# K projected and stored one batch further ahead, with a third K buffer in memory

**Profiler page.** How to read it: one execution, slowest core, us unless ns; L and a number is a source line. 1 busy time by engine, 2 the same in 40 slices (tenths; PEclk the granted TensorE clock), 3 DMA queues, 4 the chain that set the end, 5 groups by cost and what they waited for, 6 DMA issues and landing times.

```text
span 324.7 us, 6423 instructions
## 1 busy us (share of the span) xinstructions
PE 239.8 (74%) x2262; PEld 190.4 (59%) x2262; DVE 196.1 (60%) x548; ACT 142.9 (44%) x326; POOL 135.5 (42%) x147
## 2 busy tenths in 40 slices
PE   0297458955798979969796896866617999999960
PEld 0186235744777768767674675643515888888740
DVE  4857356641365855747757477287872556655576
ACT  1255202834265765456644455343503455545310
POOL 8972300400163653626537217302027377774200
PEclk9999957997599997989979699798755999999995
DMA  6607999799469492974917922130003232340053
GB/s 148 188 34 186 166 200 138 156 200 243 60 185 192 118 220 53 240 117 128 222 25 208 182 89 97 27 110 1 13 1 97 51 97 83 84 102 19 18 184 104
DMA packets 41063, 38.86 MB, mean 120 GB/s; under 512 B 4363, under 2 KB 37143, under 8 KB 41032
## 3 DMA queue, kind: packets, MB, share of 16 engines
q1 hardware_dynamic: 39112, 34.19, 48.7%
q0 software_dynamic: 1920, 4.27, 4.7%
HBM read 29.50 MB, written 9.92 MB: 121 GB/s over the span
## 4 chain that ended last, share of the span: by engine, by line
PE 43%; DVE 20%; DMA 19%; SPq 7%; issue 5%; POOL 3%; ACT 2%; POOLq 0%; ACTq 0%; DVEq 0%
PE bank L1216 12%; DMA kst<-k_parts 7%; DMA k_parts<-kp 5%; PE bank L898 5%; PE bank L1239 4%; DMA q_parts<-qp 3%; PE bank L927 3%; DVE negm L1347 3%; SPq L478 3%; DMA x_all<-in_x_dram 3%; PE bank L952 3%; SPq L463 3%; PE bank L944 2%; PE bank L975 2%; PE bank L1243 2%
## 5 line engine op out<-in xcount | busy, mean ns | idle before, releaser
L1347 DVE TENSOR_REDUCE negm<-bank 100x1 f32<-100x361 f32 x128 | 63.0, 528 | 55.0 <-PE bank L927 54.8
L738 ACT ACTIVATE probs<-bank 128x400 f32<-128x400 f32 x96 | 45.6, 510 | 19.4 <-PE bank L944 18.1
L927 PE MATMUL bank<-kst,qst 115*100 115x361 bf16 x128 | 38.3, 352 | 20.6 <-DMA kst<-k_parts 7.6
L619 POOL TENSOR_TENSOR kr<-kf,kp 128x361 f32<-128x361 f32 x16 | 14.0, 873 | 79.4 <-ACT kp L714 79.4
L944 PE MATMUL bank<-qst,kst 115*128 115x100 bf16 x384 | 32.7, 215 | 3.0 <-ACT qst L730 2.7
L1216 PE MATMUL bank<-w_experts,xTb 128*128 x120 | 33.4, 417 | 0.4 <-issue 0.4
L663 POOL DMA_INDIRECT xg<-xn_rows,row_in x20 | 21.5, 1077 | 22.7 <-DVE row_in L1566 16.9
L927 PEld LDWEIGHTS bank<-kst,qst 115*100 115x100 bf16 x128 | 15.6, 137 | 26.0 <-issue 18.1
L944 PEld LDWEIGHTS bank<-qst,kst 115*128 115x128 bf16 x384 | 23.7, 101 | 11.8 <-ACT qst L730 4.3
L898 PE MATMUL bank<-ct_part,wkv_part 128*128 128x362 f32 x96 | 26.7, 440 | 4.6 <-DVE wkv_part L1397 3.8
L1573 DVE TENSOR_TENSOR hid<-bank,sil 128x256 f32<-128x256 f32 (+1 forms) x28 | 11.9, 425 | 25.6 <-ACT sil L778 25.4
(11 more groups left out here) (180 smaller groups left out, 474.0 us busy)
## 6 DMA issues: line engine op xcount, KB each, us to landing
kst<-k_parts SPq DMA_DIRECT2D x32, 270.8 KB, 6.9
w_experts_raw<-in_L_ffn_w_dram SPq DMA_DIRECT2D x24, 256.0 KB, 3.8
k_parts<-kp SPq DMA_DIRECT2D x16, 270.8 KB, 3.2
qst<-q_parts SPq DMA_DIRECT2D x14, 200.0 KB, 7.0
cx<-in_ctx_dram SPq DMA_DIRECT2D x8, 256.0 KB, 4.7
yb<-expert_rows SPq DMA_DIRECT2D x8, 200.0 KB
kst<-k_parts SPq DMA_DIRECT2D x16, 90.2 KB, 7.9
q_parts<-qp SPq DMA_DIRECT2D x4, 300.0 KB, 5.4
```

The lines of the kernel that those rows point to most:

```text
L619: gp.tensor_tensor(kr[:, m, :], kf[:, m, :], kp[:, m, 0, :], ALU.subtract).then_inc(s_gp, 1)
L738: act.activation(probs[g % 2][:, c, :], s_bank[c][:, 0:GQ], ACT.Exp, scale=SCALE).then_inc(s_exp, 1)
L927: pe.matmul(bank[banks[h]][0:SQ, 0:SK], queries(b, 0, ROWS, h), kst[b.odd][0:ROWS, h, 0:SK], start=True, stop=True).then_inc(s_m_mm, 1)
L1347: ve.tensor_reduce(negm[:, h:h + 1, 0], bank[banks[h]][0:SQ, 0:SK], AX_X, ALU.max, negate=True).then_inc(s_m_rd, 1)
```

**Old kernel.**

| | before |
|---|---|
| median of 3 runs | 330.32 us |
| the profiled execution, its own time | 326.48 us |
| its span | 324.7 us |
| TensorE matmul busy | 239.8 us (74%) |
| TensorE weight load busy | 190.4 us (59%) |
| VectorE busy | 196.1 us (60%) |
| ScalarE busy | 142.9 us (44%) |
| GpSimd busy | 135.5 us (42%) |
| moved by the transfer engines | 38.86 MB |
| mean granted TensorE clock | 0.883 |

**Reference program.**

```python
# x: (8, 100, 256), ctx_1024: (8, 361, 256)
x = x + xattn(layernorm(x), ctx_1024, Wq, bq, Wk, bk, Wv, bv, Wo, bo)
x = x + ffn(layernorm(x), router_w, expert_bias, w1, w2, w3, sw1, sw2, sw3)

def xattn(x1, x2, ...):
    Q, K, V = split_heads(x1 @ Wq + bq), split_heads(x2 @ Wk + bk), split_heads(x2 @ Wv + bv)
    scores = einsum('bhqd,bhkd->bhqk', Q, K) / sqrt(16)
    attn = softmax(scores, axis=-1)
    return merge_heads(einsum('bhqk,bhkd->bhqd', attn, V)) @ Wo + bo
```

**Patch.** K of batch i+3, not of batch i+2, is projected, evacuated, split and stored in iteration i. The K parts in memory get a third buffer. The prelude does K of batch 2 as well, and loads the context of batch 2 before the first K stores; the context of batch i+4 is loaded in iteration i. V keeps its distance of two batches, also in iteration B-3, which before computed none. SyncE now issues the first half of the stack, the K stores of the batch after it, the weights, and the second half of the stack.

```diff
-        k_dram = [nc.dram_tensor(f"k_parts{i}", ...) for i in range(2)]
+        k_dram = [nc.dram_tensor(f"k_parts{i}", ...) for i in range(3)]
...
+            load_ctx(at(2))
             sp.wait_ge(s_kones, 6)
             store_k(at(0), 0)
...
             stack_k(at(0), 1)
-            load_ctx(at(2))
             store_k(at(1), 0)
             store_k(at(1), 1)
             stack_k(at(1), 0)
             stack_k(at(1), 1)
+            store_k(at(2), 0)
+            store_k(at(2), 1)
             for m in range(KC):
                 store_q(1, m)
+            load_ctx(at(3))
 
             def iteration(i, weights):
                 if i.n == 0:
                     stack_q_parts(1)
-                store_k(i.plus(2), 0)
+                if i.n + 4 < B:
+                    load_ctx(i.plus(4))
+                stack_k(i.plus(2), 0)
                 if i.n + 3 < B:
-                    load_ctx(i.plus(3))
-                store_k(i.plus(2), 1)
+                    for m in range(KC):
+                        store_k(i.plus(3), m)
                 load_weights(weights)
-                stack_k(i.plus(2), 0)
                 stack_k(i.plus(2), 1)
...
             query(1)
+            ctx_hi(at(2))
+            for m in range(KC):
+                evacuate_k(at(2), m)
             def iteration(i, project=True, maxima=True, before=True):
                 if project:
-                    ctx_hi(i.plus(2))
+                    ctx_hi(i.plus(3))
...
                     if g == 0 and project:
                         for m in range(KC):
-                            evacuate_k(i.plus(2), m)
+                            evacuate_k(i.plus(3), m)
...
             def project_k(b, m):
                 if m == 0:
                     pe.wait_ge(s_ct_lo, KC * (b.n + 1))
-                wait_count(pe, s_v_ev, 2 * b.n - 1 + m)
+                wait_count(pe, s_v_ev, 1 + m if b.n == 1 else 2 * b.n - 3 + m)
+                if b.n == 2:
+                    pe.wait_ge(s_k_ev, KC + m + 1)
...
                     if t == 0:
-                        pe.wait_ge(s_k_ev, KC * (b.n + 1))
+                        pe.wait_ge(s_k_ev, KC * min(b.n + 2, B) if b.n else KC)
...
             query(1)
+            ctx_transposes(at(2))
+            for m in range(KC):
+                project_k(at(2), m)
             project_v(at(1), [0])
...
                 if project:
-                    ctx_transposes(i.plus(2))
+                    ctx_transposes(i.plus(3))
...
                         if project:
-                            project_k(i.plus(2), 0)
+                            project_k(i.plus(3), 0)
...
-            iteration(at(B - 3), ahead=0)
-            iteration(at(B - 2), project=False, ahead=1)
+            iteration(at(B - 3), project=False)
+            iteration(at(B - 2), project=False, ahead=0)
```

More of the change, by code:

```diff
@@ L259, in xattn_ffn @@
         y_dram = nc.dram_tensor("expert_rows", [NT * TOPK, D], F32, kind="Internal").ap()
-        k_dram = [nc.dram_tensor(f"k_parts{i}", [KC, HM, HD, PARTS, SK], BF16, kind="Internal").ap() for i in range(2)]
+        k_dram = [nc.dram_tensor(f"k_parts{i}", [KC, HM, HD, PARTS, SK], BF16, kind="Internal").ap() for i in range(3)]
         bank = [ctx.enter_context(nc.psum_tensor(f"bank{i}", [P, BANK], F32)) for i in range(8)]
@@ L451, in store_k @@
                 sp.wait_ge(s_kp, KC * b.n + m + 1)
-                sp.dma_start(k_dram[b.odd][m].rearrange("h d k t -> (h d) k t"), kp[:, m, :, :]).then_inc(d_k[m], 16)
+                sp.dma_start(k_dram[b.n % 3][m].rearrange("h d k t -> (h d) k t"), kp[:, m, :, :]).then_inc(d_k[m], 16)
             def stack_k(b, m):
@@ L463, in stack_k @@
                     sp.dma_start(kst[b.odd][first:first + parts * HD, m * HM:(m + 1) * HM, 0:SK],
-                                 k_dram[b.odd][m][:, :, 0:parts, :].rearrange("h d k t -> (d k) h t")
+                                 k_dram[b.n % 3][m][:, :, 0:parts, :].rearrange("h d k t -> (d k) h t")
                                  ).then_inc(d_kst[b.odd][m], 16)
@@ L638, in cut_weights @@
                 ins.then_inc(s_w, 1)
[L640 to L643, removed]
+            for n in range(5):
+                split_k(at(n))
             cut_weights(E, KC * 2 + 1)
-            split_k(at(4))
+            split_k(at(5))
             cut_weights(0, KC * 3 + 1)
-            split_k(at(5))
+            split_k(at(6))
             rstd_of(3, LN2[0])
             cut_weights(1, KC * 4 + 1)
-            split_k(at(6))
+            split_k(at(7))
             cut_weights(2, KC * 5 + 1)
-            split_k(at(7))
             rstd_of(4, LN2[1])
@@ L815, in _ @@
             query(1)
+            ctx_hi(at(2))
+            for m in range(KC):
+                evacuate_k(at(2), m)
             def iteration(i, project=True, maxima=True, before=True):
                 if project:
-                    ctx_hi(i.plus(2))
-                if not project and maxima:
+                    ctx_hi(i.plus(3))
+                if i.n == B - 2:
                     xn2_hi(0)
@@ L823, in iteration @@
                     evacuate_sums(i.plus(-1))
-                if project:
+                if maxima:
                     evacuate_v(i.plus(1))
-                if not maxima:
-                    evacuate_v(i)
                 for g in range(G):
@@ L831, in iteration @@
                         for m in range(KC):
-                            evacuate_k(i.plus(2), m)
[L833 to L837, removed]
+                            evacuate_k(i.plus(3), m)
+                    if g == 0 and i.n == B - 2:
+                        logits_transposed(0)
+                    if g == 0 and not maxima:
+                        xn2_hi(1)
                     if g == 1 and before:
@@ L848, in _ @@
             act.activation(rw_part[0][:, :, :], rw_sb[:, :, :], ACT.Copy).then_inc(s_rw_hi, 1)
-            for n in range(1, B - 2):
+            for n in range(1, B - 3):
                 iteration(at(n))
+            iteration(at(B - 3), project=False)
             iteration(at(B - 2), project=False)
@@ L884, in ctx_transposes @@
                 pe.wait_ge(d_cx[b.odd], 32 * (b.pair + 1))
-                wait_count(pe, s_m_rd, H * (b.n - 1))
+                wait_count(pe, s_m_rd, H * (b.n - 2))
                 for c in range(KC):
@@ L1085, in maximum @@
                         if maxima and max_banks[h] not in max_banks[:h] and max_banks[h] == 7:
-                            pe.wait_ge(s_k_ev, KC * (i.n + 3) if project else KC * B)
+                            if project:
+                                pe.wait_ge(s_k_ev, KC * (i.n + 4))
+                            else:
+                                pe.wait_ge(s_v_ev, 2 * (i.n + 2))
                         if maxima:
@@ L1096, in iteration @@
                         if project:
-                            pe.wait_ge(s_ct_lo, KC * (i.n + 3))
-                        if not project and maxima:
+                            pe.wait_ge(s_ct_lo, KC * (i.n + 4))
+                        if i.n == B - 2:
                             pe.wait_ge(s_x2_lo, 1)
@@ L1104, in iteration @@
                         if project:
-                            project_k(i.plus(2), 0)
-                        elif maxima:
+                            project_k(i.plus(3), 0)
+                        elif i.n == B - 2:
                             pe.wait_ge(s_rw_lo, 1)
+                            pe.wait_ge(s_v_ev, 2 * B)
                             logits_of(0)
-                        else:
+                        elif not maxima:
                             xn2_transposes(1)
@@ L1112, in iteration @@
                         if project:
-                            project_k(i.plus(2), 1)
+                            project_k(i.plus(3), 1)
                         maximum(3)
@@ L1125, in iteration @@
                     if g == 1 and before:
-                        if not project and maxima:
+                        if i.n == B - 2:
                             pe.wait_ge(s_lt, 1)
-                        transpose_heads(i.plus(-1), (s_k_ev, KC * (i.n + 2) + 1) if project else (s_o_ev, i.n - 1 + O0))
+                        if project:
+                            bank_free = s_k_ev, KC * (i.n + 3) + 1
+                        elif maxima:
+                            bank_free = s_v_ev, 2 * (i.n + 1) + 1
+                        else:
+                            bank_free = s_o_ev, i.n - 1 + O0
+                        transpose_heads(i.plus(-1), bank_free)
                     scores(i, g, 1)
@@ L1418, in _ @@
             cut_query(1)
+            ctx_lo(at(2))
             maxima_and_shifts(at(0), banks=first_max_banks)
@@ L1422, in iteration @@
                 if project:
-                    ctx_lo(i.plus(2))
+                    ctx_lo(i.plus(3))
                 if maxima:
@@ L1467, in _ @@
             router_constants()
-            iteration(at(B - 3))
```

(1 more changed line is left out.)

**Effect.** Run time went down by 4.5%.

The kernel after takes 315.14 us (median of 4 runs, 313.06 to 315.78); the kernel before, run beside it, takes 331.03 us. The ratio is 0.9553, with a 95% interval of 0.950 to 0.961: about 14.8 us less. Ratios are taken over the fast runs of both kernels alone and differ a little from the quotient of two medians, which is 0.952 here (15.9 us).

A forecast was written before the change was run, and what follows sets the result against it. In attention, TensorE was taken to bind once the K stack has arrived, but K's round trip outlasts the iteration. Sum: 330.3 - 10 (four iterations) - 1 (V) + 1 (prelude, net) = 320 us, range 311 to 331.

The forecast's parts named there:

- four iterations, minus 10 us: Attention stage, four iterations from 83.08 to 163.07 us: 80.0 us now, would take 69 to 71, minus 10.
- the prelude's wait is swallowed: Prelude: first maxima start near 52 us, plus 8, but waits ending at 74.81 and 83.08 swallow it; net about plus 1.
- The rival in which the 8 us stay whole: Prelude's 8 us stay, stack delayed, clock low, steady stage gives back only 5 us: 333 us; slower overall given 0.12.
- V out of the next-to-last iteration, minus 1 us: Next-to-last iteration: V of the last batch leaves it, minus 1 us.
- the step that carried the 10 us: Attention loop: taking K's projection, split and store out leaves the stack load waiting only for scores freeing its buffer; minus 10.
- round trip is longer than the iteration: Attention iterations: projecting, splitting, storing and reloading the next K outlasts an iteration; TensorE waits 3.63, 1.01 and 1.98 us.
- the place ahead of the weights: SyncE's queue: the stack load stands ahead of the weights; with fewer things to wait for, it starts about 5 us earlier.
- the chain's pieces of 8.11 and 8.09 us: Chain of waits in the attention stage: two long pieces are the K stack's landing, behind three issues of weights.

The follow-up runs named there:

- The first experiment: The kernel before with only SyncE's order changed: first half of the K stack issued ahead of the expert weights; 318.33 us, ratio 0.962.

**Why the prediction was right, and which step was not.**

**The main cause.** The gain comes from the transfer order on SyncE: the first half of the K stack is issued ahead of the 768 KB of expert weights. The order alone, in the kernel before, took the time from about 331.8 to 318.3 us (ratio 0.962, where the whole change has 0.955). All the rest of the change, with the weights still first, took 331.4 us (ratio 1.002). It is mostly the bytes ahead of the stack that cost. With three loads of 6 KB in all in the weights' place, and the weights behind the stack, the kernel took 320.5 us. In iterations 0 to 4 the pieces of the stack's first half then landed 4.4 to 5.9 us after their issue (medians), where they took 5.4 to 8.1 us behind the weights. The Trainium skill (DMA: Bandwidth & Descriptors, Issuing engines are not separate DMA queues) says that all issuers' transfers run on the same 16 engines; here weights and stack come from one issuer as well, and the runs show that the later of them pays.

**Why a slightly late stack costs up to 3.7 us an iteration.** Before, a wait of about 2 us or more for the stack was followed by a lower granted clock, and that lengthened the way to the next stack. From an iteration's first maximum scores to its first K store it took, in SyncE's queue, 5.6 us where the clock was 1.00 (103.33 to 108.94), and 7.2, 6.7 and 6.5 us in the iterations with 0.87 to 0.92. So each late stack helped to make the next one late. Iterations 1 to 3, whose work is the same in both kernels, gain 3.45, 1.17 and 3.73 us; of these 8.35 us 4.44 are idle time of TensorE, and 3.91 are the same work at a higher clock. That the clock follows the waits is read from the traces; it was not varied by itself.

**About right in size: four iterations, minus 10 us.** The prediction put the iteration at 17.3 us and the four from 83.08 to 163.07 at minus 10. They took 16.2 to 17.5 us and 67.13 in all, minus 12.86. But 2.66 us of this come back in the next iteration, so that over the five iterations the gain is 10.2 us. What the prediction did not see is a wait of 2.41 us for VectorE, which does the router's constants at the end of the fourth: it goes, since the last context is transposed an iteration earlier, and a wait of 1.73 us behind the same constants comes up in the next iteration.

**Right: the prelude's wait is swallowed.** The prediction expected the first maximum scores near 52 us instead of 43.6, and a net cost of 1 us. They came at 53.7 us, behind a wait of 9.97 us for ScalarE, and iteration 1 started 1.35 us late. With a separate buffer for the K parts of batch 2 that wait shrank to 1.16 us, the wait for the next context grew from 1.87 to 8.11 us, and the time stayed (315.9 us). Between 54 and 84 us the transfer engines have a busy share of 1.07 after the change; that they set the pace there fits the growth of the wait for the context, but was not tested by itself. The rival in which the 8 us stay whole is thereby refuted. The longer prelude is not free all the same: with the order alone iteration 1 starts at 81.36 us, 3.07 us earlier than after the change.

**Right in size: V out of the next-to-last iteration, minus 1 us.** From the first to the second batch of transposes for the router it takes 25.22 us before and 24.07 after. With the order alone, and with the small loads, where V is not moved, it takes 25.29 and 25.43 us; with all of the change but the stack between K stores and weights 24.08. No run moves V by itself.

**Wrong: the step that carried the 10 us.** The prediction said that each iteration's K must be projected, split, stored and reloaded for the next one, that this "round trip is longer than the iteration", and that the change takes projection, split and store out of the loop. The round trip did not have to leave the loop. With K still two batches ahead and the stack ahead of the weights, it fits: iterations 2 to 5 start with no wait for the stack. Taking projection, split and store out of the loop with the weights still first gained nothing (ratio 1.002). The prediction named the place ahead of the weights only as a second reason for an earlier start, and gave it no price of its own. It did say that the chain's pieces of 8.11 and 8.09 us, from the K stack's issue to its landing, stood behind three issues of weights (its rows do not show those), but drew nothing from it. With the order alone both are 5.9 us, and with the small loads in the weights' place 5.9 and 5.8 us: over 2 us of each was queueing behind weights. So the number came out because the change carried the order along, and that is partly luck. The first experiment still expected that the order alone would leave at least 322 us if the round trip was what binds; it took 318.3.

**What the rest of the change brings.** By how much TensorE is ahead of the kernel before, in one trace each, in us:

| at | order alone | whole change |
|---|---|---|
| start of iteration 1 | 1.72 | -1.35 |
| start of iteration 4 | 6.82 | 7.00 |
| start of iteration 5 | 8.12 | 11.51 |
| router's first transposes | 8.14 | 8.85 |
| router's second transposes | 8.07 | 10.00 |
| end | 7.9 | 10.7 |

Up to iteration 4 the longer distance gains in the loop what its prelude costs. The whole change is ahead by 2.8 us at the end, and over 1 us of that comes where V was moved. The ratios (0.962 and 0.955) differ by about 2 us, within both intervals, so the size of this rest stays open.

**Size of the whole.** Forecast 320.0 us, measured 315.1 us. The terms of the sum add up to 10 us, and the two traces show 10.7; the rest, 4 to 5 us, is the difference between the profiled execution of before (326.48 us), from which the rows were read, and its median of 331.03, and no row can place it.

**What to carry to other kernels.**

When a load that the next stage waits for shares an issuer with bulk prefetches, put the urgent load first and look at its time from issue to landing, before the pipeline is deepened: one moved line brought here most of what the deeper pipeline was credited with. A long "DMA" piece in the chain of waits can contain the queue in front of it, here over 2 of 8.1 us; see what was issued just before. And when one change moves both a distance and an order, run each alone, since the trace after cannot tell them apart. When stages are compared, check that the row that marks a boundary is the same event in both traces, with the same work between.

**What the runs showed of the hardware.**

- 768 KB of weights issued just ahead made 270.8 KB transfers land 5.4 to 6.8 us after their issue (five iterations), where with 6 KB ahead they took 4.4 to 5.6 us. Behind the stack, the weights themselves took longer: a median of 6.0 us from issue to landing over the kernel with the order alone, against 3.8 us before. The delay changes hands; no wait of TensorE in iterations 1 to 4 is put down to them there.
- Three loads of 2 KB in 256 rows each cost SyncE 1.43 to 1.51 us of issue time, and three loads of 256 KB with as many rows 1.41 to 1.50 us in most places, and 1.7 to 2.6 us in some, as at 93.53 and 111.83 us before. Issue time did not follow the bytes of the load itself. That the longer ones come from transfers already queued was not tested.
- A wait of 1 us ahead of the first maximum scores left the next K projection at 1.24 us; after waits of 1.98 to 3.63 us it took 2.15 to 2.2 us, and with the small loads 2.16 us after one of 1.49 us already. Over the three iterations with the same work the lower clock cost 3.9 us and the waits 4.4.
